# Attention and expert steps interleaved part by part, results scattered to token order by GpSimd, exponential behind the transposes

## The edit

Attention steps are split into four parts, and after each part of steps 19 to 28 one or two expert steps follow, 73 pipeline positions over 40 parts; there is no stretch of experts alone. The attention pipeline is one tile shorter (`LAG` 4). The hidden layer has one PSUM bank of its own instead of the two halves of `t_ps`, so that the hidden layer of one slot tile waits until Gelu has read that of the one before. The expert's second result and attention's values and output share one bank, the transposed slot rows and attention's products another. The exponential is taken as the transposed scores are copied from PSUM, in place of a pass before the transposes and a plain copy after them. Each slot row carries the index of its destination; GpSimd multiplies each expert result by its gate weight and scatters it to token order. The gathers of 64 indirect DMAs become ten plain loads by SP, and VectorE adds them in five groups at the end. The diff, cut to its core:

```diff
+RING, XS_RING = 4, 8
+ROW = C + 2
+WCOL, ICOL = C, C + 1
+NOWHERE = 1 << 20
...
+        k[:, K_TOKEN + c * TILES:K_TOKEN + (c + 1) * TILES] = c * TOKENS + np.arange(TILES)[None, :] * P + row[:, None]
...
-        yg_dram = nc.dram_tensor("slot_results", [SLOT_TILES * P, C], F32).ap()
+        y_dram = nc.dram_tensor("token_results", [TOP_K * TOKENS, C], F32).ap()
...
+        def everything(attention, experts, between):
+            done = 0
+            for n in range(-2, TILES + LAG):
+                for part in range(4):
+                    attention(n, part, lambda s: 0 <= n - s < TILES)
+                    due = expert_steps_due(n, part)
+                    for k in range(done, due):
+                        experts(k, lambda s: 0 <= k - s < SLOT_TILES)
+                    done = due
+                between(n)
...
+            def load_slots(q):
+                sp.dma_start(xs[:, 2 * q % XS_RING:2 * q % XS_RING + 2, :], xg_t[:, 2 * q:2 * q + 2, :]).then_inc(
+                    xs_in[q % (XS_RING // 2)], 16)
...
+            for q in range(SLOT_PAIRS):
+                for m in (2 * q - XS_RING, 2 * q - XS_RING + 1):
+                    if m >= 0:
+                        sp.wait_ge(res_out[m % RING], 16 * (m // RING + 1))
+                load_slots(q)
+            for r in range(RING):
+                sp.wait_ge(res_out[r], 16 * ((SLOT_TILES - 1 - r) // RING + 1))
+            y_t = y_dram.rearrange("(k t p) c -> k p t c", k=TOP_K, p=P)
+            for g in range(len(GROUPS) - 1):
+                ts = slice(GROUPS[g], GROUPS[g + 1])
+                for k in range(TOP_K):
+                    sp.dma_start(got[k][:, ts, :], y_t[k][:, ts, :]).then_inc(got_in[g], 16)
+            for g in range(len(GROUPS) - 1):
+                ts = slice(GROUPS[g], GROUPS[g + 1])
+                sp.wait_ge(tile_done, g + 1)
+                sp.dma_start(out_t[:, ts, :], acc[:, ts, :]).then_inc(out_done, 16)
...
+            def write_index(k):
+                return pool.tensor_copy(xn[:, :, ICOL:ROW].bitcast(I32),
+                                        kc[:, K_TOKEN + k * TILES:K_TOKEN + (k + 1) * TILES].rearrange("p (t a) -> p t a", a=1))
...
+            for m in range(SLOT_TILES):
+                u, w = m % XS_RING, m % RING
+                pool.wait_ge(biased, m + 1)
+                pool.tensor_scalar(ys[:, w, :], ys[:, w, :], xs[:, u, WCOL:ICOL], None, ALU.mult).then_inc(scaled, 1)
+                pool.wait_ge(scaled, m + 1)
+                pool.indirect_dma_start(y_dram, bass.IndirectOffsetOnAxis(ap=xs[:, u, ICOL:ROW].bitcast(I32), axis=0),
+                                        ys[:, w, :], None, bounds_check=TOP_K * TOKENS - 1,
+                                        oob_is_err=False).then_inc(res_out[w], 16)
...
+            shared_by = {"v": (wT_copied, 0), "y": (wT_copied, 0)}
+            def bank_is_read(bank):
+                semaphore, value = shared_by[bank]
+                wait_from(pe, semaphore, value)
...
+            def attention(n, part, has):
+                if n == -2 and part == 0:
+                    pe.wait_ge(wT_copied, WT_COPIES)
+                if part == 0:
+                    if has(1):
+                        pe.wait_ge(km_ready, 2 * ((n - 1) // 2) + 2)
+                        wait_from(pe, sub_done, n - 1)
+                        scores(n - 1, (0, 2)).then_inc(s_half, 1)
+                    if n % 2 == 0 and has(-2):
+                        pair = (n + 2) // 2
+                        wait_from(pe, prod_done, pair)
+                        for s in range(2):
+                            mm = pe.matmul(qk2_ps[:, s, :], wqk[:, s, :], xnT[:, 2 * pair * P:2 * (pair + 1) * P], start=True, stop=True)
+                        mm.then_inc(qk_done, 1)
+                if part == 1:
+                    if has(2):
+                        bank_is_read("v")
+                        pe.matmul(v_ps[:, 0, :], xnT[:, (n - 2) * P:(n - 1) * P], wv[:, :], start=True, stop=True).then_inc(v_done, 1)
+                        shared_by["v"] = (vbd_ready, n - 1)
+                    if has(1):
+                        pe.wait_ge(s_half, n)
+                        scores(n - 1, (1, 3)).then_inc(s_done, 1)
+                if part == 2 and has(2):
+                    pe.wait_ge(sub_done, n - 1)
+                    wait_from(pe, pT_ready, n - 2)
+                    for s in range(8):
+                        mm = pe.transpose(t_ps[:, s, :], pr[:, n % 2, 2 * s:2 * s + 2, :].rearrange("p h k -> p (h k)"), ident)
+                    mm.then_inc(t_done, 1)
+                if part == 3:
+                    if has(3):
+                        a = (n - 3) % 2
+                        pe.wait_ge(pT_ready, n - 2)
+                        pe.wait_ge(vbd_ready, n - 2)
+                        bank_is_read("y")
...
+                        shared_by["y"] = (yT_ready, n - 2)
+                    if has(4):
+                        pe.wait_ge(yT_ready, n - 3)
+                        bank_is_read("v")
+                        pe.matmul(v_ps[:, 2, :], yT[:, n % 2, :], wp[:, :], start=True, stop=True).then_inc(o_done, 1)
+                        shared_by["v"] = (acc_done, n - 3)
+            def experts(n, has):
                 if has(1):
+                    m = n - 1
                     pe.wait_ge(xsT_ready, n)
                     pe.wait_ge(wl_ready, n)
-                    wait_from(pe, hT_ready, n - 2)
+                    wait_from(pe, hT_ready, n - 1)
                     for f in range(FC):
-                        mm = pe.matmul(hidden_bank(n, a, f), wl[:, (u - 1) % RING, f * P:(f + 1) * P], xsT[:, a, :],
+                        mm = pe.matmul(m_ps[:, f, :], wl[:, m % RING, f * P:(f + 1) * P], xsT[:, m % 2, :],
                                        start=True, stop=True)
                     mm.then_inc(h_done, 1)
                 if has(2):
+                    m = n - 2
                     pe.wait_ge(hT_ready, n - 1)
-                    wait_from(pe, biased, n - 2)
+                    bank_is_read("v")
                     for f in range(FC):
-                        mm = pe.matmul(result_bank(n)[:, 0, :], hT[:, b, f, :], wl[:, (u - 2) % RING, W_2 + f * C:W_2 + (f + 1) * C],
+                        mm = pe.matmul(v_ps[:, 1, :], hT[:, m % 2, f, :], wl[:, m % RING, W_2 + f * C:W_2 + (f + 1) * C],
                                        start=(f == 0), stop=(f == FC - 1))
                     mm.then_inc(yy_done, 1)
+                    shared_by["v"] = (biased, n - 1)
+                if has(0):
+                    q = n // 2
+                    pe.wait_ge(xs_in[q % (XS_RING // 2)], 16 * (q // (XS_RING // 2) + 1))
+                    bank_is_read("y")
+                    pe.transpose(y_ps[:, 2, :], xs[:, n % XS_RING, 0:C], ident).then_inc(xsT_done, 1)
+                    shared_by["y"] = (xsT_ready, n + 1)
...
+                    act.activation(pT[:, b, :, :], t_ps[:, :, :], ACT.Exp, scale=SCALE).then_inc(pT_ready, 1)
...
-                    act.wait_ge(sub_done, n)
-                    act.activation(pr[:, a, :, :], pr[:, a, :, :], ACT.Exp, scale=SCALE).then_inc(exp_done, 1)
...
-                if has(0):
-                    act.wait_ge(xsT_done, n + 1)
-                    wait_from(act, ys_ready, n - 3)
-                    act.copy(slot_w[:, u:u + 1], xs[:, u, C:ROW]).then_inc(slot_w_ready, 1)
-                if has(3):
-                    w = (u + 1) % RING
-                    act.wait_ge(biased, n - 2)
-                    act.wait_ge(slot_w_ready, n - 2)
-                    act.activation(ys[:, w, :], ys[:, w, :], ACT.Copy, scale=slot_w[:, w:w + 1]).then_inc(ys_ready, 1)
...
+                if part == 3:
+                    if has(3):
+                        dve.wait_ge(y_done, n - 2)
+                        wait_from(dve, yT_ready, n - 3)
+                        dve.reciprocal(rsum[:, :], y_ps[:, 1, :]).then_inc(rsum_done, 1)
+                    if has(4):
+                        dve.wait_ge(o_done, n - 3)
+                        dve.tensor_tensor(acc[:, n - 4:n - 3, :], acc[:, n - 4:n - 3, :], v_ps[:, 2:3, :],
+                                          ALU.add).then_inc(acc_done, 1)
+                    if has(3):
+                        dve.wait_ge(rsum_done, n - 2)
+                        wait_from(dve, o_done, n - 4)
+                        dve.tensor_tensor(yT[:, (n - 3) % 2, :], y_ps[:, 0, :], rsum[:, :], ALU.mult).then_inc(yT_ready, 1)
+                if n + 2 < len(SHARES):
+                    route_some(n, part)
+                if part == 3:
+                    for g in range(len(GROUPS) - 1):
+                        if n == max(GROUPS[g + 1] + LAG - 1, TILES - 1 + g):
+                            combine(g)
...
+            def combine(g):
+                ts = slice(GROUPS[g], GROUPS[g + 1])
+                dve.wait_ge(got_in[g], 32)
+                dve.wait_ge(acc_done, GROUPS[g + 1])
```

(147 more changed lines are left out.)

208 lines of the change are left out of this document (33 added, 175 removed).

## The computation

```python
xn = _layernorm(x)                                   # x: (2, 2048, 128)
# attention
q, k, v = split(einsum('btc,fc->btf', xn, w_attn))   # 64-token chunks, 16 heads of 8
q, k = _apply_rope(q), _apply_rope(k)
p = softmax(einsum('bnqhd,bnkhd->bnhqk', q, k) / sqrt(8))
a = einsum('btc,oc->bto', einsum('bnhqk,bnkhd->bnqhd', p, v), w_proj)
# experts
topv, topi = lax.top_k(xn @ gate_w + gate_b, 2)
topw = softmax(topv)
for e in range(8):                                   # w: topw where e is one of topi, else 0
    m += (gelu(xn @ w1[e] + b1[e]) @ w2[e] + b2[e]) * w[:, e]
return x + a + m
```

## The kernel as it stood

| what | value |
|---|---|
| median of the timed runs | 396.36 us |
| the profiled execution: its own time / its span | 399.16 us / 397.3 us |
| busy PE, DVE, ACT, POOL | 320.7, 289.9, 241.7, 133.7 us |
| scores' maximum (one for each attention tile), first and last start | 42.9 and 381.6 us |
| attention at a steady pace, 90 to 130 us | two tiles in each 10 us |
| POOL scatters before the experts, first and last start | 54.1 and 134.9 us |
| PE waits for the first slot rows | 13.5 us, until 139.68 us |
| first gather of results on the chain that ended last | 301.95 us |
| last add of expert results starts | 394.47 us |

### Profiler output for the unedited kernel

One profiled execution on the slowest core, in us unless ns is written; L12 is line 12 of the kernel. 1 busy time (PEld: TensorE's weight loads), 2 busy tenths in 40 slices (PEclk: granted clock), 3 DMA queues, 4 the chain that ended last, 5 costly groups with the idle time before them and its releaser, 6 DMA issues. The chain is left out here.

```text
span 397.3 us, 10728 instructions
## 1 busy us (share of the span) xinstructions
PE 320.7 (81%) x3808; PEld 262.5 (66%) x3808; DVE 289.9 (73%) x618; ACT 241.7 (61%) x719; POOL 133.7 (34%) x147
## 2 busy tenths in 40 slices
PE   0865499888896086999999999999968997798882
PEld 0853256555554076999999999999944675555561
DVE  5877798999997045666666666666765799999895
ACT  3811346677675044677787887878665566656660
POOL 3500047777777500000000000000004777777740
PEclk9995559999999559999999999999997789989896
DMA  8999951111111101122222222222201123223321
GB/s 234 213 184 145 322 155 54 57 55 51 52 55 57 56 12 28 54 66 70 70 65 69 75 75 66 68 70 71 63 29 33 50 68 79 73 71 81 82 68 54
DMA packets 48705, 32.80 MB, mean 83 GB/s; under 512 B 4080, under 2 KB 45456, under 8 KB 48656
## 3 DMA queue, kind: packets, MB, share of 16 engines
q1 hardware_dynamic: 44560, 23.72, 25.7%
q0 software_dynamic: 4096, 8.43, 7.4%
HBM read 16.40 MB, written 15.73 MB: 81 GB/s over the span
## 5 line engine op out<-in xcount | busy, mean ns | idle before, releaser
L409 POOL DMA_INDIRECT sb_xn<-slot_results,sb_pos x32 | 30.9, 966 | 175.5 <-DMA slot_results<-sb_ys 166.1
L649 ACT ACTIVATE sb_hT<-t_ps,sb_wl 128x128 f32<-128x128 f32 x252 | 71.8, 368 | 27.0 <-PE t_ps L544 27.0
L383 POOL DMA_INDIRECT slot_rows<-sb_xn,sb_pos x64 | 62.1, 971 | 53.8 <-DVE sb_late L843 34.7
L957 DVE COPY sb_wl<-sb_expert_weights 128x1156 f32 x71 | 54.2, 763 | 27.0 <-issue 27.0
L467 PE MATMUL s_ps<-sb_km,sb_rot 32*64 32x256 f32 x512 | 47.6, 443 | 29.6 <-DVE sb_probs L931 29.4
L555 PE MATMUL y_ps<-sb_wl,sb_hT 128*128 128x128 f32 x504 | 66.8, 276 | 1.2 <-DVE sb_ys L975 0.6
L544 PE MATMUL t_ps<-sb_xsT,sb_wl 128*128 128x128 f32 x504 | 66.8, 276 | 0.1
L555 PEld LDWEIGHTS y_ps<-sb_wl,sb_hT 128*128 128x128 f32 x504 | 61.4, 192 | 1.8 <-issue 0.9
L544 PEld LDWEIGHTS t_ps<-sb_xsT,sb_wl 128*128 128x128 f32 x504 | 61.2, 192 | 0.4 <-DVE sb_xsT L967 0.3
L631 ACT COPY sb_probsT<-t_ps 128x1024 f32<-128x1024 f32 x32 | 32.4, 1013 | 30.0 <-PE t_ps L496 30.0
L640 ACT ACTIVATE sb_probs<-sb_probs 128x1024 f32<-128x1024 f32 x32 | 33.8, 1056 | 20.3 <-DVE sb_probs L931 20.3
(11 more groups left out here) (104 smaller groups left out, 449.1 us busy)
## 6 DMA issues: line engine op xcount, KB each, us to landing
slot_rows<-sb_zeros SPq DMA_DIRECT2D x1, 4644.0 KB, 32.9
sb_xs<-slot_rows SPq DMA_DIRECT2D x36, 129.0 KB, 2.2
slot_results<-sb_ys SPq DMA_DIRECT2D x35, 128.0 KB, 1.8
sb_expert_weights<-in_L_ffn_w SPq DMA_DIRECT2D x1, 2048.0 KB, 36.3
sb_expert_weights<-in_L_ffn_w SPq DMA_DIRECT2D x8, 256.0 KB, 5.8
out<-sb_acc SPq DMA_DIRECT2D x16, 128.0 KB
sb_acc<-in_L_attn_x SPq DMA_DIRECT2D x3, 384.0 KB, 5.9
slot_rows<-sb_xn,sb_pos POOLq DMA_INDIRECT x64, 2.3
```

What stands on the lines that cost most here:

```text
L383: pool.indirect_dma_start(xg_dram, bass.IndirectOffsetOnAxis(ap=pos[:, k, t:t + 1], axis=0), xn[:, t, :], None).then_inc(scattered[h], 16)
L409: pool.indirect_dma_start(got[k][:, t, :], None, yg_dram, bass.IndirectOffsetOnAxis(ap=pos[:, k, t:t + 1], axis=0)).then_inc(gathered[m % ...
L649: ins = act.activation(hT[:, a, f, :], hidden_bank(n, a, f), ACT.Gelu, bias=wl[:, (u - 1) % RING, W_B1 + f:W_B1 + f + 1])
L957: dve.tensor_copy(wl[:, u:u + 1, :], wall[:, bass.ds(e, 1), :]).then_inc(wl_ready, 1)
```

## Expected

It took TensorE and VectorE, both nearly full and waiting for each other, as the bound: 140 us start plus 213 us mixed steps gives 353, plus some 37 gives 390, less 3 gives 387 us, between 366 and 408 us.

## Measured

New time over old: 1.051, so slower.

The changed kernel took 419.26 us (median), the kernel before 397.94 us in the same comparison: a ratio of 1.051, 95% interval 1.039 to 1.063. The ratio leaves out one execution of the changed kernel, 425.18 us, that fell in a slower state. Its profiled execution took 418.42 us with a span of 416.6 us. The forecast was 387 us with a range up to 408 us, so it missed in direction too.

What follows compares the result with a forecast made beforehand.

Steps and rivals of the forecast that it cites:

- The start: Steps up to 18, attention alone: unchanged, ending near 140 us, as the scatters do.
- The mixed steps: Steps 19 to 28, attention and expert work mixed: 213 us after the start, ending at 353 us.
- TensorE's own work: Steps 19 to 28: ten attention tiles at 4.2 us and 71 expert steps at 1.89 us, 176 us.
- the term for the waits: Steps 19 to 28: 33 back-to-back waits of 0.8 us plus 40 shared-bank waits of 0.4 us, 42 us less a few hidden.
- price for a back-to-back step: Where two expert steps follow directly, 33 times: 0.8 us each, waiting for copied rows and for Gelu through the single bank.
- VectorE nearly full: Steps 19 to 28: VectorE needs about 167 us, including 0.38 us idle before each weight copy; nearly full like TensorE.
- The prediction's rival: Steps 19 to 28: VectorE's maximum and subtraction delay copies, TensorE idles 4 us more per step, about 415 us; slower by over 1%: 0.23.
- The gathers and the end: After the mixed steps: gathers and 13.5 us slot-row wait gone; last attention steps, grouped adds and store take some 37 us.

## Afterwards

### Why the prediction was wrong

**The main cause.** The kernel is slower because the expert step lost its slack: the hidden layer has one PSUM bank where it had two, and the slot rows are transposed at the end of a step where they were transposed at its head. With the rows first again and a second bank for the hidden layer, and nothing else changed, the mixed kernel took 397.7 us against 419.3 us; the kernel before took 398. Neither alone does it: rows first alone took 418.5 us, two banks alone 410.5 us. The two loops are nearly equally long (transpose, copy, matmuls 2.63 us; matmuls, Gelu, the same bank 2.38 us), so that each hides behind the other. With both undone a back-to-back step takes 1.90 us, as in the kernel before (1.89 us). The longer step doesn't need mixing: with all expert steps in one block it is 2.63 us too (422.9 us in one run).

**A second cause, not foreseen.** The prediction sized the waits for rows and for Gelu and never asked which tables ScalarE holds. Gelu and the exponential alternate in each of ten mixed steps: 22 loads of 1.28 us where there were two. With Identity in place of Gelu the changed kernel took 408.0 us, 11 us less. This isn't a sum on top of the first cause: with two banks and rows first the same swap gave 4.3 us (397.7 to 393.4 us).
The Trainium skill, "ScalarE: Activation LUTs", section "Table sets: the hidden batching unit", lists Gelu and the exponential as anchors of different sets and says to group functions by set; the 22 loads agree. Its section "What ACT_TABLE_LOAD costs" gives about 1,283 ns for the load, which the trace shows too, and about 2.66 us for a switch with its drain. Here the exponential starts 1.29 us after the load does (224.80 to 226.09 us), so the measurement decides: 1.3 us.

**The start, right.** The prediction had the steps of attention alone end near 140 us, together with the scatters. The first slot rows reached TensorE at 142.8 us.

**The mixed steps, where it failed.** The prediction gave the ten mixed steps 213 us: 176 us of TensorE's own work and about 37 us for the lost slack, which it named rightly (waits for the copied rows, for Gelu through the one bank, and for VectorE at the shared banks). They took 239 us, from 142.8 to 381.7 us. The step that failed is the term for the waits: what they cost beside the 176 us was about 60 us, not 37. Its price for a back-to-back step was near: 0.8 us, and 2.63 us less 1.89 us is 0.74. It put the table loads at nothing, and with them the nine waits of up to 2.3 us for a Gelu behind the exponential, 19.2 us of the 40 us that TensorE stood idle. And it took TensorE's own work as fixed, while TensorE was busy 197.8 us, 22 us more. Estimates for these 22 us:

- about 14 us stand beside the waits themselves. A back-to-back step grew by 0.74 us, of which 0.47 us is idle; the other 0.27 us is TensorE at work longer, as the matmuls on both sides of a wait no longer overlap and the eight hidden matmuls last 1.16 us instead of 1.06. There are 51 such waits in the mixed steps.
- about 5 us are the clock. The granted clock was 0.56 from 143 to 150 us, while the expert pipeline filled, with TensorE busy 5.89 us, and 0.83 in two stretches of 10 us, busy 7.19 us in each.
- 2 us are a misread row: 16.90 us busy in 20 us were divided by four tiles, but the scores' maxima start at 84.44, 89.35, 95.12 and 100.01 us, 5.2 us apart, so a tile takes 4.4 us of TensorE and not 4.2.

The table loads aren't the whole miss: without them the changed kernel took 408.0 us, the upper end of the range and still slower than the kernel before.

**VectorE nearly full, wrong.** The prediction had VectorE need 167 us of 213. It was busy 132 us of 238. Of the 167 us, 27 were the gap before each of 71 weight copies; the trace has such a gap before 38 of them, 15.6 us in all. The prediction's rival was that VectorE's maximum and subtraction delay the row copies, 4 us in each step. In the changed kernel this hardly shows, as TensorE waits for Gelu at that place anyway. Where that wait is gone it appears: with Identity in place of Gelu eight more waits for rows, of up to 1.2 us, stand behind the subtraction, and with two banks alone the same. So the rival's mechanism is real, at about a third of its price.

**The gathers and the end, right.** The last 35 us came as forecast (37): attention steps that start 4.7 us apart, the steps that drain, the grouped additions. So the loads in place of gathers do what they were meant to. The expected gain went into the expert steps: of the kernel before, 257.6 us lay behind its first slot rows (139.7 to 397.3 us); of the changed kernel 273.8 us. With two banks and rows first the mixed steps took 218 us, 5 us over the forecast, and even then the kernel only drew level with the one before (397.7 us against a forecast of 387 us); without table swaps as well it took 393.4 us, 1.1% under the kernel before, and TensorE was busy 196.0 of 217 us from 143 to 360 us. No run undid the moved exponential, the shorter attention pipeline or the scatters by themselves, so what each of these gave or cost isn't shown.

The Trainium skill, "Perfetto Trace Analysis", section "Matmuls" under "Optimizing Tensor Performance", says to rotate independent matmul groups through different PSUM banks, so that the evacuation of one overlaps the matmuls of the next. These runs bear this out with a condition: two banks gave 9 us while the rows came late (419.3 to 410.5 us) and 21 us once they came early (418.5 to 397.7 us).

### What to carry to other kernels

Before interleaving two pipelines, list what each held for itself (PSUM banks, order inside a step, ScalarE's table) and what it must now share; a step that was bound by one engine turns into a loop of handovers when its second buffer goes. Where two such loops are nearly equally long, undoing one shows little: test both alone and together. Price a wait by what it adds from one step to the next, not by the idle time alone. And read the pace of a stage from the start times of one repeated instruction, not from a window that you divide by a round count.

### What the runs showed of the hardware that wasn't expected

- GpSimd's multiplication of 128x128 floats takes 0.60 us alone and 1.22 us beside a weight copy of VectorE (at 235.06 us in the kernel with all expert steps in one block and two banks), and 1.62 us beside a rope addition and a weight copy (at 244.32 us in the changed kernel); the mean there is 0.75 us. The Trainium skill, "GPSIMD Engine Reference", section "Key points", says that GpSimd shares its SBUF interfaces with VectorE and contends with its two-port modes and with operations of two SBUF inputs. The rope addition reads two tiles in SBUF, which agrees; which mode the weight copy runs in, the traces don't show.
- Between that multiplication and the scatter that reads its result GpSimd stands still for 0.77 us, in 69 of 71 cases, though both are its own instructions. In series with a scatter of 1.02 us this gives about 2.4 us for each tile at best, more than an expert step of the kernel before (1.89 us).
- Faster expert steps gained nothing in the kernel with all expert steps in one block: 422.9 us with a smooth pace of 2.63 us, and, with rows first and two banks, 428.1 us in bursts of 1.9 to 2.1 us a step that ended in waits for GpSimd's chain. One run each, so the 5 us between them are not certain.
